# A macaron transformer block: first expert loop's tiles ordered by sequence, with attention's opening chain inside the loop

## The diff under test

Tiles of the first expert layer are ordered by the sequence in which their first row lies: within an expert the rows stay in token order, and the tiles that begin in sequence 0 come first, for all experts, then those that begin in sequence 1, and so on. The rows of sequence 0 lie then in the first 8 + 7 = 15 tiles, those of sequence 1 in the first 23. The loop is written out in full on every engine, and attention's opening is set between its tiles: gathers of sequence 0 from tile 25 of GpSimd, its combination on VectorE (steps 25, 26), its norm on ScalarE (step 30), `turn_x` at step 31, projections at steps 32 to 34, one score block and one maximum in each step from 38 to 69, all in the bank `ps_spare`; the gathers, combination and norm of sequence 1 too. The gathered rows are held 8 deep in place of 4, and their transpose has one bank in place of two. The constants in `kx`, `qx` and `vx` are cleared by DMA ahead of the loop, and not by memsets of GpSimd within it. Rows of `x`, of the results and of the output are laid out so that a partition holds four neighbouring tokens (2 KB pieces). The expert of each tile comes from a small product on TensorE.

```diff
-AHEAD = 4
-LAG = 6
+AHEAD = 4
+XS_DEEP = 8
+FIRST_TURN = 31
+FIRST_SCORE = 38
...
 # route(), VectorE: place of each row
-                step(nc.vector.tensor_tensor(fill[:], running[:, :, TT - 1:TT].to_broadcast([P, E, MAXT]), tile_steps[:], ALU.is_gt))
-                nc.vector.tensor_reduce(tiles_e[:], fill[:], AX.X, ALU.add)
+                step(nc.vector.tensor_scalar(tiles_i[:], running.rearrange("p e (b t) -> p e b t", t=BT)[:, :, :, BT - 1], float(P - 1), None,
+                                             ALU.add))
...
+                step(nc.vector.tensor_tensor(by_batch(onward), by_batch(onward), over_t(ahead_of[:]), ALU.mult))
+                step(nc.vector.tensor_tensor(by_batch(onward), by_batch(onward), over_t(open_one), ALU.add))
+                step(nc.vector.scalar_tensor_tensor(where[:], onward[:], float(P), over[:], ALU.mult, ALU.add))
...
 # GpSimd
             for t in range(NT):
-                if t >= AHEAD:
-                    pool.wait_ge(xsT_ps, done(t - AHEAD))
+                if t >= XS_DEEP:
+                    pool.wait_ge(xsT_ps, done(t - XS_DEEP))
                 nc.gpsimd.indirect_dma_start(
...
-                if t >= LAG:
-                    prepare(t - LAG)
+                if t == 25:
+                    tiles_stored(pool, 8 + E - 1)
+                if 25 <= t < 29:
+                    gather(0, (2 * t - 50, 2 * t - 49), 8 + E - 1)
+                if t == 31:
+                    deviation(0)
+                if t == 37:
+                    tiles_stored(pool, 16 + E - 1)
+                if 37 <= t < 45:
+                    gather(1, (t - 37,), 16 + E - 1)
+                if t == 46:
+                    for g in range(G):
+                        expand_v(0, g)
+                if t == 48:
+                    combine(1)
+                if t == 58:
+                    add_bo(0)
+                if t == 60:
+                    norm(1)
...
             def attention():
-                for k in range(AHEAD):
-                    pool.wait_ge(y_stored[k], 16 * uses(k))
-                gather(0)
-                combine(0)
-                norm(0)
-                gather(1)
-                add_bo(0)
-                combine(1)
-                norm(1)
+                tiles_stored(pool, NT)
                 gather(2)
-                for g in range(G):
-                    expand_v(0, g)
...
 # SyncE
             def store_results():
                 for t in range(NT):
+                    if t == 34:
+                        store_qk(0, 0)
+                        store_qk(0, 1)
+                    if t == 36:
+                        for g in range(G - 1):
+                            expand_qk(0, g)
+                    if t == 61:
+                        place_max(0, 0)
                     sp.wait_ge(y_sb, done(t))
                     sp.dma_start(y_slots[t * P:(t + 1) * P], ys[:, t % AHEAD, :]).then_inc(y_stored[t % AHEAD], 16)
...
+            clear(kx_flat)
+            clear(qx[:].rearrange("p g j n -> p (g j n)").bitcast(F32))
+            sp.wait_ge(tokens_ready, 1)
+            clear(vx[:].rearrange("p t h r -> p (t h r)"))
...
 # ScalarE
-            tiles(act, step)
+            for n in range(NT):
+                if n == FIRST_TURN - 1:
+                    norm_first()
+                elif n == FIRST_TURN:
+                    turn_x_out(0)
+                elif n == FIRST_TURN + 1:
+                    high(0, 0)
+                elif n == FIRST_TURN + 2:
+                    high(0, 1)
+                elif n == FIRST_TURN + 3:
+                    v_out(0)
+                elif n == FIRST_SCORE + 19:
+                    max_out(0, 0)
+                elif n == FIRST_SCORE + 22:
+                    turn_x_out(1)
+                if n + 2 < NT:
+                    fetch(n + 2)
+                if n + 1 < NT:
+                    hidden(n + 1)
...
 # TensorE
             def attention():
-                turn_x(0)
-                project_qk(0, 0)
-                project_qk(0, 1, ps_first[0])
-                project_v(0, ps_first[1])
-                pe.wait_ge(qk_low, 1)
-                turn_x(1)
-                pe.wait_ge(qk_low, 2)
-                pe.wait_ge(v_sb, 1)
-                for u in range(2):
-                    for j in range(J):
-                        for c in range(BT):
-                            scores(0, u, j, c, 16 * u + 4 * j + c)
-                    if u == 0:
-                        pe.wait_ge(xbT_sb, 2)
-                        turn_max(0, 0)
+                pe.wait_ge(h_act, done(NT - 1))
+                pe.wait_ge(h_dve, done(NT - 1))
+                pe.wait_ge(y_sb, done(NT - 1))
                 pe.wait_ge(s_max, 2 * J * BT)
...
-            tiles(pe, step)
+            for n in range(NT):
+                i = n - FIRST_SCORE
+                if n == FIRST_TURN:
+                    turn_x(0)
+                elif n == FIRST_TURN + 1:
+                    project_qk(0, 0)
+                elif n == FIRST_TURN + 2:
+                    pe.wait_ge(qk_low, 1)
+                    project_qk(0, 1)
+                elif n == FIRST_TURN + 3:
+                    pe.wait_ge(qk_low, 2)
+                    project_v(0)
...
+                if n + 2 < NT:
+                    turn(n + 2)
+                if n + 1 < NT:
+                    up(n + 1)
+                if i == 0:
+                    pe.wait_ge(at_ones, 16)
+                    pe.wait_ge(v_sb, 1)
...
+                if 0 <= i < 2 * J * BT:
+                    scores(0, i // 16, i // BT % J, i % BT, True)
+                down(n)
...
 # VectorE
-            tiles(dve, tile_step)
+            for n in range(NT):
+                i = n - FIRST_SCORE
+                if n + 2 < NT:
+                    turned(n + 2)
+                if n + 1 < NT:
+                    hidden(n + 1)
+                if n == FIRST_TURN - 6:
+                    dve.wait_ge(rows_in, 16 * TOPK * BT)
+                    combine_first(0)
...
+                elif n == FIRST_TURN + 1:
+                    low(0, 0)
+                elif n == FIRST_TURN + 2:
+                    low(0, 1)
+                elif 0 <= i < 2 * J * BT:
+                    maximum(0, i // 16, i // BT % J, i % BT, True)
...
+                result(n)
```

More of the change, by code:

```diff
@@ L52 @@
 AHEAD = 4
-LAG = 6
+XS_DEEP = 8
+BE = NB * E
+FIRST_TURN = 31
+FIRST_SCORE = 38
 HOTS = 4
@@ L144, in build @@
         vx = sb("vx", [P, BT, HEADS, 32])
+        v_rows = sb("v_rows", [P, BT, HEADS, HD])
+        xb = sb("xb", [P, BT, D])
+        xbT = sb("xbT", [P, S])
+        q_parts = sb("q_parts", [P, 2, S], F32R)
+        k_parts = sb("k_parts", [P, 2, S], F32R)
+        neg_max = sb("neg_max", [P, 2, J, BT])
+        max_split = sb("max_split", [P, 2, 2, J, BT], F32R)
+        max_parts = sb("max_parts", [2 * J * BT, 2, P], F32R)
+        gap = sb("gap", [P, TT])
+        den = sb("den", [P, TT])
+        shifted_mean = sb("shifted_mean", [P, BT])
         with ExitStack() as ffn_only:
@@ L149, in sb_ffn @@
                 return ffn_only.enter_context(nc.sbuf_tensor(name, shape, dt))
[L151 to L155, removed]
+            xnT = rows[:].rearrange("p t j d -> p (t j d)").rearrange("p (b n) -> p b n", b=2)
+            room = vx[:].rearrange("p t h r -> p (t h r)").rearrange("p (a n) -> p a n", a=8)
+            score, score2, hit, pick0, pick1 = [room[:, i].rearrange("p (t e) -> p t e", e=E) for i in range(5)]
+            totals, running = [room[:, 5 + i].rearrange("p (e t) -> p e t", e=E) for i in range(2)]
+            over = room[:, 7].rearrange("p (t e) -> p t e", e=E)
+            pick = (pick0, pick1)
+            where = xbT[:, 0:TT * E].rearrange("p (t e) -> p t e", e=E)
+            onward = xbT[:, TT * E:2 * TT * E].rearrange("p (t e) -> p t e", e=E)
+            where_j = [xb[:, 2 * j:2 * j + 2, :].rearrange("p t d -> p (t d)").rearrange("p (t e) -> p t e", e=E) for j in range(TOPK)]
             picked = sb_ffn("picked", [P, TT, E], BF16)
@@ L158, in build @@
             key = sb_ffn("key", [P, TT])
[L159 to L168, removed]
+            tiles_i = sb_ffn("tiles_i", [P, E, NB], I32)
+            tiles_eb = sb_ffn("tiles_eb", [P, E, NB + 1])
+            tiles_be = sb_ffn("tiles_be", [P, NB, E])
+            ends = sb_ffn("ends", [P, NB, E])
+            base = sb_ffn("base", [P, NB, E])
+            opened = sb_ffn("opened", [P, E, NB])
+            open_end = sb_ffn("open_end", [P, BE + 1])
+            ahead_of = sb_ffn("ahead_of", [P, E, NB])
+            earlier_rows = sb_ffn("earlier_rows", [P, E, NB])
             slot_f = sb_ffn("slot_f", [P, TOPK, TT])
@@ L267, in build @@
         dve_waited = sem("dve_waited")
-        at_consts = sem("at_consts")
+        cleared = sem("cleared")
+        at_ones = sem("at_ones")
+        vx_ones = sem("vx_ones")
+        shifted_ready = sem("shifted_ready")
+        expert_ready = sem("expert_ready")
+        expert_ps = sem("expert_ps")
```

(208 more changed lines are left out.)

189 lines of the change are left out of this document (81 added, 108 removed).

## What the kernel has to compute

```python
def _L0_ffn_ref(x, Wr, br, W1, b1, W2, b2):        # 8 experts, top 2, D = 128, H = 512
    scores = jnp.einsum('bsd,de->bse', x, Wr) + br
    _, topk_idx = jax.lax.top_k(scores, 2)
    indicator = jax.nn.one_hot(topk_idx, E).sum(-2)
    weights = jax.nn.softmax(jnp.where(indicator > 0, scores, -inf), axis=-1)
    out = jnp.zeros_like(x)
    for i in range(E):
        xi = x * indicator[..., i:i + 1]
        h = relu(jnp.einsum('bsd,dh->bsh', xi, W1[i]) + b1[i])
        out = out + (jnp.einsum('bsh,hd->bsd', h, W2[i]) + b2[i]) * weights[..., i:i + 1]
    return out
# x: 8 sequences x 512 tokens x 128, float32; attention has 16 heads of 8
x = x + 0.5 * _L0_ffn_ref(_layernorm(x), ...)
x = x + _L0_attn_ref(_layernorm(x), ...)           # softmax over the 512 keys of the sequence
x = x + 0.5 * _L0_ffn_ref(_layernorm(x), ...)
```

## The kernel as it stood

| | us |
|---|---|
| median of 3 runs | 920.52 |
| lowest, highest | 919.04, 924.06 |
| the profiled execution's own time | 920.17 |
| its span in the profile | 918.4 |
| PE busy | 783.9 (85%) |
| DVE busy | 640.9 (70%) |
| ACT busy | 537.5 (59%) |
| POOL busy | 466.6 (51%) |

### Profiler output for the unedited kernel

How to read it: one execution, slowest core, us unless ns; L and a number is a source line. 1 busy time by engine, 2 the same in 40 slices (tenths; PEclk the granted TensorE clock), 3 DMA queues, 4 the chain that set the end, 5 groups by cost and what they waited for, 6 DMA issues and landing times.

```text
span 918.4 us, 20219 instructions
## 1 busy us (share of the span) xinstructions
PE 783.9 (85%) x5040; PEld 541.7 (59%) x5041; DVE 640.9 (70%) x1884; ACT 537.5 (59%) x1158; POOL 466.6 (51%) x631
## 2 busy tenths in 40 slices
PE   3459999994236999999999999999999999989970
PEld 1119999994124455555555555555555469989970
DVE  6784555552148888888888888888888636666647
ACT  2385666662102676667666676666767667647750
POOL 5187777643767025256465564352421427776540
PEclk9758999998566999999999999999999999989995
DMA  9202222221242525426255272452622302222219
GB/s 328 78 3 66 65 63 63 65 64 40 96 112 75 168 78 165 124 78 215 78 164 148 77 213 77 142 148 80 192 77 81 101 25 86 81 72 84 75 58 268
DMA packets 98647, 98.15 MB, mean 107 GB/s; under 512 B 9968, under 2 KB 82928, under 8 KB 96464
## 3 DMA queue, kind: packets, MB, share of 16 engines
q1 hardware_dynamic: 89936, 79.08, 28.8%
q0 software_dynamic: 8640, 18.24, 6.6%
HBM read 42.29 MB, written 53.94 MB: 105 GB/s over the span
## 4 chain that ended last, share of the span: by engine, by line
PE 75%; DVE 12%; POOL 4%; issue 4%; ACT 2%; DMA 2%; DVEq 0%; POOLq 0%; ACTq 0%; SPq 0%
PE psum L1231 14%; PE psum L1243 13%; PE psum L1222 12%; PE psum L1104 7%; PE psum L1115 7%; PE psum L1133 7%; PE psum L1146 6%; DVE neg_max L1691 3%; DVE x L1614 2%; POOL rows L545 1%; PE psum L1178 1%; ACT tile_row L1008 1%; PE psum L1095 1%; PE psum L1124 1%; ACT tile_row L1006 1%
## 5 line engine op out<-in xcount | busy, mean ns | idle before, releaser
L1691 DVE TENSOR_REDUCE neg_max<-psum 128x1 f32<-128x512 f32 x512 | 329.2, 683 | 57.9 <-PE psum L1222 56.9
L950 ACT ACTIVATE xn<-psum 128x512 f32<-128x512 f32 x512 | 276.7, 596 | 128.7 <-PE psum L1231 125.9
L1231 PE MATMUL psum<-qx,kx 128*128 128x512 f32 x512 | 228.9, 452 | 4.0 <-DVE neg_max L1691 3.1
L1222 PE MATMUL psum<-kx,qx 128*128 128x512 f32 x512 | 206.7, 412 | 3.5 <-DVE neg_max L1691 1.9
L1231 PEld LDWEIGHTS psum<-qx,kx 128*128 128x128 f32 x512 | 96.6, 190 | 135.1 <-ACT xn L950 109.3
L1243 PE MATMUL psum<-xn,vx 128*32 128x512 f32 x1024 | 137.2, 608 | 0.7 <-ACT xn L950 0.7
L1222 PEld LDWEIGHTS psum<-kx,qx 128*128 128x128 f32 x512 | 100.2, 196 | 30.9 <-DVE neg_max L1691 15.3
L726 POOL DMA_INDIRECT y_rows<-ys,row_to x71 | 69.5, 979 | 53.4 <-DVE ys L1605 39.2
L702 POOL DMA_INDIRECT xs<-xn_rows,token x71 | 67.8, 955 | 46.0 <-PE psum L1095 38.0
L1104 PE MATMUL psum<-xsT,w_up 128*128 128x128 f32 x568 | 77.5, 280 | 2.0
L1133 PE MATMUL psum<-xsT,xn 128*128 128x128 f32 x568 | 77.0, 280 | 0.6 <-ACT xn L891 0.6
(11 more groups left out here) (213 smaller groups left out, 977.1 us busy)
## 6 DMA issues: line engine op xcount, KB each, us to landing
x_slots<-unfilled SPq DMA_DIRECT2D x32, 576.0 KB
qk_rows<-q_parts SPq DMA_DIRECT2D x16, 512.0 KB
qk_rows<-k_parts SPq DMA_DIRECT2D x16, 512.0 KB, 3.7
qx<-qk_rows SPq DMA_DIRECT2D x32, 256.0 KB
kx<-qk_rows SPq DMA_DIRECT2D x32, 256.0 KB
rows<-x_slots SPq DMA_DIRECT2D x71, 72.0 KB
w_all<-in_experts SPq DMA_DIRECT2D x8, 578.0 KB, 8.6
y_slots<-ys SPq DMA_DIRECT2D x71, 64.0 KB, 1.5
```

Of the source, the lines that this page charges most:

```text
L950: nc.scalar.activation(probs[:, c % 2, j, :], ps_st[place], ACT.Exp, scale=HD ** -0.5).then_inc(exp_sb, 1)
L1222: nc.tensor.matmul(bank, qx[:, g, j, c * P:(c + 1) * P], kx[:, g, j, :], start=True, stop=True).then_inc(s_ps, 1)
L1231: nc.tensor.matmul(ps_st[place], kx[:, g, j, c * P:(c + 1) * P], qx[:, g, j, :], start=True, stop=True).then_inc(st_ps, 1)
L1691: nc.vector.tensor_reduce(neg_max[:, g % 2, j, c:c + 1], bank, AX.X, ALU.max, negate=True).then_inc(s_max, 1)
```

## Measured

The kernel now needs 5.8% less time.

The changed kernel takes 867.87 us (median of 4 runs, 867.35 to 868.66), beside 922.27 us for the kernel before on the same chip. The ratio is 0.9415, with a 95% interval of 0.9382 to 0.9447. The prediction was 873 us, 862 to 886. The span in the profile falls from 918.4 to 866.9 us, by 51.5 us; the medians lie 54.4 us apart, as the profile of the kernel before is of one of its quicker executions.

What follows compares the result with a forecast made beforehand. The prediction took TensorE to bound the loop, busy 68.78 of 70 us. It summed 73.4 + 5 - 21.2 - 2 - 2 - 7 = 46 us saved from 920.5, 874 us, and predicted 873 us, between 862 and 886.

Steps and rivals of the forecast that it cites:

- chain taken out of the path: Between the last tile's store and steady attention: a chain of engines mostly waiting for each other goes, 73.4 us saved.
- the loop written out: Device loop over tiles: every fourth tile's slower up and down mostly comes back, at most 8 us, counted as 5.
- products moved into TensorE's queue: Expert loop on TensorE: 32 score blocks add 13.2 us, transposes, projections and turned maxima an estimated 8 us.
- stalls in the loop: Expert loop: result stores queue behind the spreading of q and k, with only four buffers; 7 us lost.
- longer placing chain, later start: VectorE's placing of tokens: the chain gets longer, 2 us lost.
- hand-over at the loop's end: Passage from the end of the expert loop to what follows: 2 us lost.
- behind the start of steady attention: From the start of steady attention to the kernel's end: the prediction's sum held no term for it.
- The price of a score block: Each score block added to TensorE's loop was taken as 0.412 us, 13.2 us for 32.
- The maxima: VectorE in the loop: 32 maxima of 0.683 us, some 22 us, should be hidden in its free time.
- The fear of an exposed round trip in each tile: Maxima and score blocks in one bank cost 2 us in 40 tiles, 80 us, giving 947 us; slower had chance 0.03.
- The wait that was named: Result stores in the loop wait behind the transfers spreading q and k in the same queue; part of 7 us.

## Review

### Why the prediction was right

The main cause of the outcome is the place of attention's opening. Before, a chain of 73.9 us in which the engines mostly wait for each other stood between the expert loop and steady attention. With the opening alone put back behind the loop, the otherwise changed kernel took 910.4 us; with it inside, 867.9 us. That is 42.6 of the some 53 us. Of these, 27.7 us come with the gathers, combination, norm, projections and loads of q and k, and 14.9 us with the 32 score blocks and maxima and the transpositions among them: with only the latter put behind the loop the kernel took 882.8 us. The loop written out brings most of the rest: the kernel before with that alone took 911.7 us, 9.2 us less.

The prediction had the mechanism and the size nearly right (873 us, 862 to 886), but several terms of its sum were off, in both directions. That the sum came so near is in part luck: the products cost less than it put down and the stalls and the later start more, so that these errors cancel in part. Each step is set beside what the traces show, in us:

| step of the prediction | predicted | measured |
|---|---|---|
| chain taken out of the path | -73.4 | -73.9 (216.65 to 290.5 us in the trace before) |
| the loop written out | -5 | -8.0 (loop alone 137.3, before 145.3; with nothing but the writing out 136.5, so -8.8) |
| products moved into TensorE's queue | +21.2 | at most +14.5 (11.0 with the scores, the turned maxima, the transposition of sequence 1 and what waits they bring; about 3.5 for the transposition of sequence 0 and the projections) |
| stalls in the loop | +7 | about +14.3 (17.8 for the opening without scores, less those 3.5; a remainder, of which the two stalls below are some 12) |
| longer placing chain, later start | +2 | +5.3 (first `up` at 76.71, not at 71.37) |
| hand-over at the loop's end | +2 | +0.5 |
| behind the start of steady attention | 0 | -4.4 (627.9 us to the end before, 623.5 after) |
| sum | -46 | -51.5 of span (terms rounded) |

**The price of a score block was mis-sized.** It was taken as 0.412 us, the mean length of its record. In the steady part of the changed loop the chain gives it 0.24 us between `up` and `down`; the record's remainder overlaps the next product. (A score block has one record, unlike the float32 blocks of `up` with two.) So 32 blocks at 0.24 us are 7.7 us by this estimate and not 13.2. The Trainium skill, "TensorE: Matmul & The Clock Gate", section "Step-by-step: what each phase is for", gives the like for a stream of products of 512 columns: about 216 ns from one to the next, as the drain of one overlaps the next, while a single one costs more. This trace comes near it with its 0.24 us.

**The maxima were rightly taken as hidden.** VectorE works 76% of the time in that stretch, TensorE 99% (64.14 of 65 us). The fear of an exposed round trip in each tile, since all blocks share one bank, fell: a tile there takes about 2.2 us (the `up` at 182.92 and the next at 185.08 us) where one without a score block takes 1.90. The prediction had put 2 us on each of 40 tiles for it; only 32 of them hold a score block. A maximum shows in the path twice, where a transposition had to wait for it in the same bank: TensorE stands 0.37 us before the turned maxima (at 211.50 us) and 0.17 us before the transposition of sequence 1 (at 218.70 us), and each of these two tiles takes some 3.0 us.

**The stalls were named by half and under-priced.** The prediction put 7 us on them and expected them where q and k are spread, from the stores of results behind those transfers in the same queue. In the changed kernel another wait ends last at that place: TensorE reaches the first score block before `qx` and `kx` are loaded. The store of q and k takes 7.13 us on the chain and the loads 4.93 us, TensorE stands 4.9 us, and what it does next is slow: the following `down` takes 2.07 us and not 0.89, with the clock granted at 0.50 from 167.6 to 172.5 us. By the distances from `up` to `up` this costs about 8 us. The wait that was named is real too: with the score blocks behind the loop VectorE waited 6.69 us for a store of results behind the same transfers, and TensorE stood 5.2 us. So a later first score block alone would probably not remove this stall; no run tried it.

The other stall, about 4 us, was not foreseen. GpSimd's power for the norm of sequence 0 waits 6.63 us for VectorE's variance, in the same queue as the gathers of the next tiles. TensorE stands 2.2 us and then runs a tile in 1.83 + 1.56 us, at a granted clock of 0.53. With the power placed three gathers later this stall vanished and steady attention began 3.0 us sooner (240.4 us).

**The start is later by more than the placing chain.** VectorE's chain of placing is 3.3 us longer: its first operation behind it begins at 46.59 us, before at 43.29, and the last one on the tokens at 69.11 us, before at 65.38. In addition the first gathered rows let TensorE start 5.1 us after GpSimd began their gather (70.20 to 75.29 us), before 3.0 us (66.85 to 69.84 us); the 2.47 us in the chain of the kernel before belong to the second gather, and are no measure for the first. Only the traces speak for the cause: the clearing of `vx` (1 MB) is issued at that moment, and the DMA engines were busy at 0.60 in the 6 us in which those rows landed (72 to 78 us), before at 0.11 (66 to 72 us). No run took it away.

**What follows the start of steady attention was put at nothing, and took 4.4 us less.** Steady attention now starts on an engine that has just run the loop. In its first 10 us the granted clock is 1.00, before it was 0.72 (290.4 to 300.4 us), and the first product with v comes 3.8 us after the start and not 6.1. But the opening's place does not account for the 4.4 us: with the opening put back behind the loop, what follows took 624.5 us, already 3.4 us less than before. And with nothing changed but the place of GpSimd's power it took 621.8 us, 1.7 us less than in the changed kernel. Single profiles can't settle differences of this size, and the cause stays open.

### What to carry to other kernels

If a serial chain of small operations stands between two phases that fill an engine, look for the data dependence that puts it there. Here only the order of the tiles kept a sequence from being complete before the last tile; a new order that costs a few microseconds of placing let 73.9 us of chain vanish at the price of a loop that is 28.8 us longer (166.1 and 137.3 us) and starts 5.3 us later. When work is put between the tiles of a loop, an operation that waits for another engine must not stand ahead of the loop's own loads in an in-order queue. Price an added product by the distance between starts in the chain (0.24 us here), not by the length of its record (0.41 us).

### What was not expected of the hardware

The device loop of four tiles costs 8.8 us (145.3 us from the first `up` to the last `down`, written out 136.5). It has 16 passes, and the loss shows at the 15 turns from one to the next (the prediction counted 17): about 0.6 us each. There `up` and `down` take 1.13 and 1.12 us and not 0.89 each, at a granted clock of 1.00, and 0.14 us of idle time stand ahead of them. Behind 4.9 us in which TensorE was idle the granted clock was 0.50, its lower level of 1.2 GHz, from 167.6 to 172.5 us: the score block at 167.63 us has 0.77 us in the chain, those late in the loop 0.24. Behind the 2.2 us of idle time of the first stall it was 0.53 (139.1 to 142.0 us). So here an idle stretch of the engine cost more than its length.
